# Issuing two of four lag loads from ACT's queue in an eight-core mixer and MLP kernel

## Chip, cores and metric

The kernel runs on the 8 cores of one Trainium2 chip, four cores to a die. Each core works on its own rows and reads its own copy of the inputs; the cores exchange nothing. The metric is the device time of the slowest core in microseconds. The profile is of one execution; its page is that of the slowest core.

## What is computed

The input x has 8 sequences of 256 rows of 512 numbers. First a gated mixer: context channels serve as keys and values, the outer product of 8 channels with each other is convolved along the sequence axis of 512 with a learned filter per head (32 heads, `ssm_kernel`) plus a skip factor `D`, and is contracted with the normalised x. Then a gated stack of six MLP blocks of 512 to 2048 to 512 with a residual and, between blocks, a layer norm.

```python
kv = einsum('bhil,bhjl->bijhl', k, v)
y = irfft(rfft(kv, n=2*L) * rfft(ssm_kernel, n=2*L), n=2*L)[..., :L]
out = einsum('bijhl,bhil->bjhl', y + kv * D, q)

for i in range(6):
    x = gelu(x @ W1[i].T + B1[i]) @ W2[i].T + B2[i] + x
    if i < 5: x = layernorm(x) * LN_G[i] + LN_B[i]

x = x + tanh(g_xattn) * mixer(ctx, ctx, layernorm(x), ssm_kernel, D)
x = x + tanh(g_ffn) * mlp(layernorm(x))
```

## The kernel before

Each core has two tiles A and B of 128 rows by 512 and four heads, two for each tile. The convolution is done as matmuls: for each head a lag matrix (`lags[:, h, :]`, 128 x 512) is loaded from the filter `taps` so that row p begins p elements further on; 128 rows of 2 KB are read from some 2.5 KB of memory. VectorE (DVE) adds the head's skip factor onto one diagonal of it (`add_skip`, L961), and TensorE (PE) multiplies it with products of context columns (`pairs`; `conv`, L551).

Every engine runs its own list in order, and semaphores tie the lists together. What bears on the start is this.

- SP (SyncE) issues nearly all loads, in the order written in L469 to L487: context A, x[A], lags 0, x[B], lags 1, context B, lags 2, lags 3 (each 256 KB), then weights (512 KB each). Each of the first eight has a semaphore of its own.
- ACT (ScalarE) first issues two tiny loads on its own queue, the gates (L791) and the skip factors (L793), then runs a first activation that loads its table (L796), and then waits for the turned context (L696).
- PE runs 5 warm-up matmuls (`keep_warm`, L641, two passes each in the trace), turns context A (L515), spreads the row of gates and skip factors over 128 partitions (L647, which waits for both tiny loads), runs 10 more warm-up matmuls and starts the first convolution (L551), which waits for lags 0 with its skip (`lags_ready`) and the first near products.
- DVE begins with the statistics of x[A] (L951), then forms the far and the first near products from the turned context (L371, L380), adds the skip to lags 0 (L961, waits for the load and for ACT's scaled diagonal, L786), and goes on with further near products and the normalisation of x[A]. Lags 1 gets its skip after the statistics of x[B].

The functions of the mixer after that, and the six MLP layers, whose matmuls are ordered by hand in `steps`, are not touched.

Of the kernel before, what the change touches and what calls it, by code (L numbers as in the profile page):

```python
# [17 lines left out]
P = 128  # L18
# [13 lines left out]
def flat(ap):  # L32
    return ap.rearrange("p a n -> p (a n)")


def mixer_mlp_kernel(nc, x, ctx_in, gates, taps, skip, w1, w2, bias1, bias2, gamma, beta, gamma_cols, beta_cols, out):
    NT, _, D = x.shape
    NL, NQ = w1.shape[0], w1.shape[1]
    HEADS = taps.shape[0]
# [16 lines left out]
    def plain(L):  # L56

        return 6 if L == 0 else 3
# [98 lines left out]
    def plain_down(L, t, X):  # L157

        return L == 0 and X == A and t < plain(0)

    def lo_engine(L, t, who):
        return "pool" if who == A and t > 0 else "dve"
# [33 lines left out]
    with ExitStack() as ctx:  # L196
        def sb(name, shape, dt=F32, scope=ctx):
            return scope.enter_context(nc.sbuf_tensor(name, shape, dt))

        def sem(name):  # L200
            return ctx.enter_context(nc.semaphore(name))
# [32 lines left out]
        with ExitStack() as scope:  # L234
# [5 lines left out]
            lags = sb("lags", [P, HEADS, D], F32, scope)  # L240
# [33 lines left out]
        def split_views(item):  # L274

            name, L, p = item
            raw = raw_pair(name, L, p)
            if name == "w1":
                s = w1_slot[item]
                return raw, w1_hi[:, s], w1_lo[:, s]  # L280
            (hi, at), (lo, _) = w2_half("hi", 2 * p), w2_half("lo", 2 * p)
            return raw, hi[:, at:at + 2, :], lo[:, at:at + 2, :]
# [18 lines left out]
        dma_lags = [sem(f"dma_lags{h}") for h in range(HEADS)]  # L301
# [62 lines left out]
        def norm_no(L, X):  # L364
            return 2 * L + X + 1
# [40 lines left out]
        def wait_split(eng, item):  # L406
            eng.wait_ge(w_lo_ready, lo_no[item])

        def hidden_lo(eng, L, t, who):
# [6 lines left out]
            else:  # L416
                full = ps[:, h_bank(n), 2 * P:2 * P + wide]
            eng.tensor_tensor(h_lo[:, t, c], full, h_hi[:, t, c].bitcast(F32), ALU.subtract  # L418
                              ).then_inc(h_ready[lo_engine(L, t, who)], 1)

        block = ctx.enter_context(nc.Block())


        @block.sync
        def _(sp):
            def load_pair(name, L, p):

                turn, place = divmod(NPAIR * L + p, len(places_of[name]))
                if turn:
                    pL, pp = divmod(NPAIR * L + p - len(places_of[name]), NPAIR)  # L430
                    if name == "w1" and 2 * pp < plain(pL):
                        sp.wait_ge(up_done, up_no[pL, min(2 * pp + 1, plain(pL) - 1), B])
                    if name == "w1" and 2 * pp + 1 >= plain(pL):
                        wait_split(sp, (name, pL, pp))
                    if name == "w2":
                        wait_split(sp, (name, pL, pp))
                        if plain_down(pL, 2 * pp, A):
                            sp.wait_ge(down_done, down_no[pL, min(2 * pp + 1, plain(pL) - 1), A])
                elif place >= 4:
                    sp.wait_ge(y1_ready, NT)  # L440
                source = {"w1": w1, "w2": w2}[name][L, p // 2]
                sp.dma_start(flat(places_of[name][place]), source[:, (p % 2) * 2 * D:(p % 2 + 1) * 2 * D]
                             ).then_inc(dma_w[name][place], 16)

            def load_w1(L, *pairs):
                for p in pairs:
                    load_pair("w1", L, p)

            def load_w2(L, *pairs):
                for p in pairs:  # L450
                    load_pair("w2", L, p)

            def across(table, L):
                row = table[L:L + 1]
                return bass.AP(tensor=row.tensor, offset=row.offset, ap=[[0, P], [1, D]])

            def load_vectors(L):
                if L:
                    sp.wait_ge(base_ready, norm_no(L - 1, B))
                    sp.dma_start(vec_gamma[:], across(gamma, L - 1)).then_inc(dma_vec, 16)  # L460
                    sp.dma_start(vec_beta[:], across(beta, L - 1)).then_inc(dma_vec, 16)
                sp.dma_start(vec_b2[:], across(bias2, L)).then_inc(dma_vec, 16)

            def load_lags(h):

                sp.dma_start(lags[:, h, :], bass.AP(tensor=taps.tensor, offset=h * taps.shape[1] + 1,
                                                    ap=[[1, P], [1, D]])).then_inc(dma_lags[h], 16)

            sp.dma_start(ca[:, A, :], ctx_in[A]).then_inc(dma_c[A], 16)  # L469
            sp.dma_start(y1[:, A, :], x[A]).then_inc(dma_x[A], 16)  # L470
            load_lags(0)
            sp.dma_start(y1[:, B, :], x[B]).then_inc(dma_x[B], 16)
            load_lags(1)
            sp.dma_start(ca[:, B, :], ctx_in[B]).then_inc(dma_c[B], 16)
            load_lags(2)
            load_lags(3)
            load_w2(0, 0, 1)
            load_w2(0, 2, 3)
            sp.dma_start(b1[:], bias1).then_inc(dma_b1, 16)
            load_vectors(0)  # L480
            load_w1(0, 0, 1, 2, 3)
            sp.dma_start(g_cols[:], gamma_cols).then_inc(dma_const, 16)
            sp.dma_start(b_cols[:], beta_cols).then_inc(dma_const, 16)
            load_w1(0, 4)
            load_w2(0, 4)
            load_w1(0, 5)
            load_w2(0, 5, 6)  # L487
            for L in range(NL):
                load_w1(L, 6, 7)
                load_w2(L, 7)  # L490
                if L < NL - 1:
                    load_w1(L + 1, 0, 1)
                    load_w2(L + 1, 0, 1)
                    load_vectors(L + 1)
                    load_w1(L + 1, 2, 3)
                    load_w2(L + 1, 2)
                    load_w1(L + 1, 4)
                    load_w2(L + 1, 3)
                    load_w1(L + 1, 5)
                    load_w2(L + 1, 4, 5, 6)  # L500
            sp.wait_ge(fin_ready, 2)
            sp.dma_start(out[A], base[:, A, :]).then_inc(dma_out, 16)
            sp.wait_ge(fin_ready, 3)
            sp.dma_start(out[B][:, 0:D // 2], base[:, B, 0:D // 2]).then_inc(dma_out, 16)
            sp.wait_ge(dma_out, 16 * (NT + 1))
# [185 lines left out]
        def _(act):  # L691
# [12 lines left out]
            def squares(T, h):  # L704

                act.wait_ge(cT_ready, T + 1)
                at = (T * LC * 2 + h) * NB * WRAP
                act.activation(free_view(pairs, (2 * T + h) * LC * PAIRS, [[PAIRS, LC], [R, NB], [1, R]]),
                               free_view(cT, at, [[2 * NB * WRAP, LC], [WRAP, NB], [1, R]]), ACT.Square
                               ).then_inc(squares_ready, 1)  # L710
# [10 lines left out]
            def split_hi(item):  # L721

                name, L, p = item
                act.wait_ge(*arrived(name, L, p))
                if name == "w1":
                    n = w1_items.index(item)
                    if n >= W1_SLOTS:
                        _, pL, pp = w1_items[n - W1_SLOTS]
                        act.wait_ge(up_done, up_no[pL, 2 * pp + 1, BOTH])
                    elif n == 0:  # L730
                        act.wait_ge(y1_ready, NT)
                elif L:
                    act.wait_ge(down_done, max(down_no[L - 1, 2 * p + i, X] for i in (0, 1) for X in (A, B)))
                elif p >= NPAIR // 2:
                    act.wait_ge(y1_ready, NT)
                raw, hi, _ = split_views(item)
                act.activation(flat(hi), flat(raw), ACT.Copy).then_inc(w_hi_ready, 1)  # L737
# [41 lines left out]
            def spread_gate_and_skip():  # L779
# [5 lines left out]
                for h in range(HEADS):  # L785
                    act.activation(anti_skip[:, h, :], anti[:], ACT.Identity, scale=gate_skip[:, 2 + h:3 + h]  # L786
                                   ).then_inc(anti_skip_ready, 1)
                    if h == 0:
                        squares(A, 1)

            act.dma_start(row[:, 0:2], bass.AP(tensor=gates.tensor, offset=0, ap=[[0, 1], [1, 2]])  # L791
                          ).then_inc(dma_row, 16)
            act.dma_start(row[:, 2:2 + HEADS], bass.AP(tensor=skip.tensor, offset=0, ap=[[0, 1], [1, HEADS]])  # L793
                          ).then_inc(dma_row, 16)
            act.wait_ge(const_ready, 1)
            act.activation(table_first[:], half_power[:], ACT.Tanh)  # L796
            spread_context(A)
# [390 lines left out]
```

## Time and profile before

| | us |
|---|---|
| three runs: median | 342.79 |
| three runs: lowest, highest | 325.41, 342.86 |
| profiled execution: its own time | 324.71 |
| profiled execution: span of the slowest core (core 2) | 322.8 |
| spans of the eight cores | 319.9 to 322.8 |
| PE busy on core 2 | 314.0 (97%) |
| DVE, ACT, POOL busy on core 2 | 221.1, 192.1, 122.1 |

The span runs from the first to the last instruction of a core. Busy time of PE is modelled, as matmuls are pipelined. In a row of the timeline stand start, duration, engine, line, operation and tiles, and in brackets how long the engine was idle before and what ended that idle time; an engine name with a q is its queue of issued transfers. A row with x10 or x20 merges that many instructions, and its duration is that of them all.

### The profile page before, as it was taken

How to read it: one execution, taken by the hardware profiler on the slowest of the kernel's cores; microseconds unless marked ns; L12 is line 12 of the kernel's file. 1: busy time of each engine (PE TensorE's matmuls, PEld its weight loads, DVE VectorE, ACT ScalarE, POOL GpSimd, SP SyncE). 2: the span in 40 equal slices, each digit the busy share in tenths (PEclk: the TensorE clock that was granted, in tenths of full speed). 3: DMA queues.
4: the chain of work that ended last, by engine and by line, in shares of the span. 5: the costliest groups of instructions: out<-in, count | busy, mean ns of one | idle time of the engine just before them, and what ended most of it. 6: DMA issues, size and time to landing. Idle time of an engine off the chain costs nothing.

```text
span 322.8 us, 5638 instructions; the slowest of 8 cores (319.9 to 322.8 us)
## 1 busy us (share of the span) xinstructions
PE 314.0 (97%) x2006; PEld 277.4 (86%) x2006; DVE 221.1 (68%) x424; ACT 192.1 (60%) x373; POOL 122.1 (38%) x185
## 2 busy tenths in 40 slices
PE   7989999997999999999999999999999999999996
PEld 7867869996889998899998899998899988899984
DVE  2996978756669964679863679754599645699521
ACT  4453227856279972379871499761599840799420
POOL 2493660000398000596001594003692003899100
PEclk9999999999999999999999999999999999999999
DMA  6993049999628999238999059996079893060001
GB/s 150 301 264 110 0 76 266 251 344 297 232 50 191 260 280 255 109 106 142 314 278 286 18 143 193 255 317 233 3 178 268 297 259 140 14 186 2 0 2 65
DMA packets 18176, 57.59 MB, mean 178 GB/s; under 512 B 2404, under 2 KB 2660, under 8 KB 18148
## 3 DMA queue, kind: packets, MB, share of 16 engines
q1 hardware_dynamic: 18000, 57.09, 63.0%
q8 instruction: 17, 0.28, 0.3%
q14 instruction: 11, 0.09, 0.2%
q10 hardware_dynamic: 148, 0.13, 0.1%
HBM read 56.69 MB, written 0.52 MB: 177 GB/s over the span
## 4 chain that ended last, share of the span: by engine, by line
PE 89%; DMA 5%; DVE 3%; ACT 1%; issue 0%; POOL 0%; DVEq 0%; POOLq 0%
PE ps L634 13%; PE ps L636 13%; PE ps L635 13%; PE ps L597 11%; PE ps L609 9%; PE ps L611 9%; PE ps L610 9%; DMA w_raw<-w 5%; PE ps L551 5%; PE ps L641 2%; PE ps L575 2%; PE ps L618 2%; DVE w_lo_a L403 1%; DVE h_lo L418 0%; DVE w_lo L403 0%
## 5 line engine op out<-in xcount | busy, mean ns | idle before, releaser
L609 PE MATMUL ps<-xT_hi,w_hi 128*128 128x256 f32 x300 | 83.2, 277 | 0.0
L611 PE MATMUL ps<-xT_hi,w_lo 128*128 128x256 f32 x300 | 83.2, 277 | 0.0
L610 PE MATMUL ps<-xT_lo,w_hi 128*128 128x256 f32 x300 | 83.1, 277 | 0.0
L757 ACT ACTIVATE h_hi<-ps,b 128x256 fp32r<-128x256 f32 (+1 forms) x111 | 49.4, 445 | 43.8 <-PE ps L611 32.9
L859 POOL TENSOR_SCALAR var_eps<-mv 128x1 f32<-128x1 f32 x12 | 2.6, 217 | 158.0 <-DVE mv L1030 158.0
L609 PEld LDWEIGHTS ps<-xT_hi,w_hi 128*128 128x128 f32 x300 | 56.3, 188 | 3.4
L610 PEld LDWEIGHTS ps<-xT_lo,w_hi 128*128 128x128 f32 x300 | 56.4, 188 | 2.9
L418 DVE TENSOR_TENSOR h_lo<-ps,h_hi 128x256 fp32r<-128x256 f32 (+1 forms) x101 | 38.5, 384 | 29.3 <-ACT ps L758 29.1
L611 PEld LDWEIGHTS ps<-xT_hi,w_lo 128*128 128x128 f32 x300 | 56.3, 188 | 0.0
L758 ACT ACTIVATE ps<-ps,b 128x256 f32<-128x256 f32 (+1 forms) x101 | 42.9, 425 | 0.0
L634 PE MATMUL ps<-w_hi_b,h_hi 128*128 128x512 f32 x96 | 38.2, 398 | 1.9 <-DVE h_lo L418 1.9
L636 PE MATMUL ps<-w_hi_b,h_lo 128*128 128x512 f32 x96 | 37.8, 394 | 0.0
L635 PE MATMUL ps<-w_lo_b,h_hi 128*128 128x512 f32 x96 | 37.6, 392 | 0.0
L634 PE MATMUL ps<-w_hi_a,h_hi 128*128 128x512 f32 x90 | 37.3, 414 | 0.0
L403 DVE TENSOR_TENSOR w_lo<-w_raw,w_hi 128x1024 fp32r<-128x1024 f32 x26 | 32.6, 1253 | 5.5 <-ACT w_hi L737 5.4
L635 PE MATMUL ps<-w_lo_a,h_hi 128*128 128x512 f32 x90 | 35.6, 396 | 0.0
L636 PE MATMUL ps<-w_hi_a,h_lo 128*128 128x512 f32 x90 | 35.4, 393 | 0.0
L890 POOL TENSOR_TENSOR base<-base,vec_both 128x128 f32<-128x128 f32 x40 | 34.2, 885 | 0.8
L770 ACT ACTIVATE xT_full<-ps,b_cols,g_cols 128x128 f32<-128x128 f32 x20 | 8.1, 454 | 43.7 <-PE ps L575 43.7
L597 PEld LDWEIGHTS ps<-xT_full,w_raw 128*128 128x128 f32 x240 | 28.4, 192 | 2.9 <-issue 2.3
L403 DVE TENSOR_TENSOR w_lo_a<-w_raw,w_hi_a 128x1024 fp32r<-128x1024 f32 x20 | 25.5, 1277 | 7.0 <-ACT w_hi_a L737 6.5
L884 POOL TENSOR_TENSOR base<-xn,vec_both 128x128 f32<-128x128 f32 x40 | 29.3, 762 | 0.1
(104 smaller groups left out, 552.5 us busy)
## 6 DMA issues: line engine op xcount, KB each, us to landing
w_raw<-w SPq DMA_DIRECT2D x71, 512.0 KB, 13.8
w_raw_late<-w SPq DMA_DIRECT2D x25, 512.0 KB, 11.1
vec_b<-bias SPq DMA_DIRECT2D x6, 256.0 KB, 12.5
vec_both<-gamma SPq DMA_DIRECT2D x5, 256.0 KB, 10.1
vec_both<-beta SPq DMA_DIRECT2D x5, 256.0 KB, 10.0
lags<-taps SPq DMA_DIRECT2D x4, 256.0 KB, 8.9
ca<-ctx_in SPq DMA_DIRECT2D x2, 256.0 KB, 6.1
y<-x SPq DMA_DIRECT2D x2, 256.0 KB, 5.9
```

What stands on the lines that cost most here:

```text
L403: eng.tensor_tensor(flat(lo), flat(raw), flat(hi).bitcast(F32), ALU.subtract).then_inc(w_lo_ready, 1)
L418: eng.tensor_tensor(h_lo[:, t, c], full, h_hi[:, t, c].bitcast(F32), ALU.subtract).then_inc(h_ready[lo_engine(L, t, who)], 1)
L597: last = pe.matmul(ps[:, bank, 0:P], raw_pair("w1", L, t // 2)[:, t % 2, c * P:(c + 1) * P], xT_full[:, c, cols(who)], start=(c == 0), sto ...
L609: pe.matmul(acc_h, hi, xT_hi[:, c, :], start=(c == 0), stop=False)
L610: pe.matmul(acc_h, hi, xT_lo[:, c, :], start=False, stop=False)
L611: last = pe.matmul(acc_h, lo, xT_hi[:, c, :], start=False, stop=(c == LC - 1))
L634: pe.matmul(acc, h_hi[:, t, rows], hi, start=(t == 0), stop=False)
L635: pe.matmul(acc, h_hi[:, t, rows], lo, start=False, stop=False)
L636: pe.matmul(acc, h_lo[:, t, rows], hi, start=False, stop=(t == NH - 1)).then_inc(down_done, 1)
L757: act.activation(h_hi[:, t, c], source, ACT.Gelu, bias=bias)
L758: act.activation(into, source, ACT.Gelu, bias=bias).then_inc(gelu_done, 1)
L890: last = pool.tensor_tensor(into, into, vec_beta[:, part], ALU.add)
```

## The change

`load_lags` moves out of SP's block and takes the issuing engine as an argument. ACT issues lags 0 as its first instruction and lags 1 after its two tiny loads. SP no longer issues these two; its other loads keep their order. Semaphores and consumers are the same.

```diff
+        def load_lags(eng, h):
+
+            eng.dma_start(lags[:, h, :], bass.AP(tensor=taps.tensor, offset=h * taps.shape[1] + 1,
+                                                 ap=[[1, P], [1, D]])).then_inc(dma_lags[h], 16)
+
...
             sp.dma_start(ca[:, A, :], ctx_in[A]).then_inc(dma_c[A], 16)
             sp.dma_start(y1[:, A, :], x[A]).then_inc(dma_x[A], 16)
-            load_lags(0)
             sp.dma_start(y1[:, B, :], x[B]).then_inc(dma_x[B], 16)
-            load_lags(1)
             sp.dma_start(ca[:, B, :], ctx_in[B]).then_inc(dma_c[B], 16)
-            load_lags(2)
-            load_lags(3)
+            load_lags(sp, 2)
+            load_lags(sp, 3)
...
+            load_lags(act, 0)
             act.dma_start(row[:, 0:2], bass.AP(tensor=gates.tensor, offset=0, ap=[[0, 1], [1, 2]])
                           ).then_inc(dma_row, 16)
             act.dma_start(row[:, 2:2 + HEADS], bass.AP(tensor=skip.tensor, offset=0, ap=[[0, 1], [1, HEADS]])
                           ).then_inc(dma_row, 16)
+            load_lags(act, 1)
             act.wait_ge(const_ready, 1)
             act.activation(table_first[:], half_power[:], ACT.Tanh)
```

## Rows read from the trace of the kernel before

**Rows 1.** The page, part 4: chain that ended last, share by engine.

```profile
PE 89%; DMA 5%; DVE 3%; ACT 1%; issue 0%; POOL 0%; DVEq 0%; POOLq 0%
```

**Rows 2.** Spans and mean granted TensorE clock of three of the cores.

```profile
core 0: 321.9 us, clock 0.999
core 1: 320.5 us, clock 1.000
core 2: 322.8 us, clock 0.998
```

**Rows 3.** Timeline of core 2, its first 13 us.

```profile
0.73 0.38 SPq L469 DMA_DIRECT2D ca<-ctx_in  x1
0.74 0.52 ACTq L791 DMA_DIRECT2D row<-gates  x1
...
1.16 0.42 SPq L470 DMA_DIRECT2D y<-x  x1
1.28 0.23 ACTq L793 DMA_DIRECT2D row<-skip  x1
...
1.63 0.44 SPq L466 DMA_DIRECT2D lags<-taps  x1
...
1.68 2.50 PE L641 MATMUL ps<-ident 128*128 128x128 f32 x10 [1.68 <-POOL ident L916]
2.11 0.43 SPq L472 DMA_DIRECT2D y<-x  x1
...
3.97 1.06 PE L515 MATMUL ps<-ident,ca 128*128 128x128 f32 x4
...
4.96 0.59 PE L647 MATMUL ps<-row,ones_row 1*128 1x6 f32 x2
5.07 0.87 ACT L696 ACTIVATE cT<-ps 128x512 f32<-128x512 f32 x2 [2.03 <-PE ps L515]
...
5.48 3.59 PE L641 MATMUL ps<-ident 128*128 128x128 f32 x20
...
5.61 0.69 DVE L951 BATCH_NORM_STATS2 st<-y 128x6 f32<-128x512 f32 x1 [5.61 <-DMA y<-x]
...
6.83 0.42 DVE L380 TENSOR_TENSOR pairs<-cT 128x256 f32<-128x256 f32 x1
...
8.02 0.29 DVE L961 TENSOR_TENSOR lags<-anti_skip,lags 128x128 f32<-128x128 f32 x1 [0.77 <-DMA lags<-taps]
...
8.91 2.11 PE L551 MATMUL ps<-pairs,lags 128*128 128x288 f32 x8
...
12.21 0.31 DVE L961 TENSOR_TENSOR lags<-anti_skip,lags 128x128 f32<-128x128 f32 x1
```

**Rows 4.** Tiles ca, y and lags on core 2, in this order: issue to landing.

```profile
DMA to landing us min/median/max: 2.7/6.1/9.4
...
DMA to landing us min/median/max: 4.4/5.9/7.3
...
DMA to landing us min/median/max: 6.4/8.9/9.8
```

**Rows 5.** Timeline of core 1: second warm-up, add of lags 0, first convolution.

```profile
5.29 2.50 PE L641 MATMUL ps<-ident 128*128 128x128 f32 x20
...
8.34 0.29 DVE L961 TENSOR_TENSOR lags<-anti_skip,lags 128x128 f32<-128x128 f32 x1 [1.73 <-DMA lags<-taps]
...
8.69 2.21 PE L551 MATMUL ps<-pairs,lags 128*128 128x288 f32 x8 [0.90 <-DVE lags L961]
```

**Rows 6.** Timeline of core 0: second warm-up, first convolution.

```profile
5.53 4.64 PE L641 MATMUL ps<-ident 128*128 128x128 f32 x20
...
9.96 2.38 PE L551 MATMUL ps<-pairs,lags 128*128 128x288 f32 x8
```

**Rows 7.** Window 1.7 to 10 us, core 2; last: clock, DMA share, GB/s.

```profile
1.70:10.00 8.30, 8.30 (x41) 7.74 (x42) 3.48 (x13) 4.50 (x11) 1.15 (x3) 1.00 0.90 209
```

**Rows 8.** Waits of PE on core 2: total, times, longest.

```profile
PE ps L634 <- DVE h_lo L418: 1.9, 1, 1.9
```

More of the change, by code:

```diff
@@ L462, in load_vectors @@
                 sp.dma_start(vec_b2[:], across(bias2, L)).then_inc(dma_vec, 16)
-            def load_lags(h):
-                sp.dma_start(lags[:, h, :], bass.AP(tensor=taps.tensor, offset=h * taps.shape[1] + 1,
-                                                    ap=[[1, P], [1, D]])).then_inc(dma_lags[h], 16)
             sp.dma_start(ca[:, A, :], ctx_in[A]).then_inc(dma_c[A], 16)
             sp.dma_start(y1[:, A, :], x[A]).then_inc(dma_x[A], 16)
-            load_lags(0)
             sp.dma_start(y1[:, B, :], x[B]).then_inc(dma_x[B], 16)
-            load_lags(1)
             sp.dma_start(ca[:, B, :], ctx_in[B]).then_inc(dma_c[B], 16)
-            load_lags(2)
-            load_lags(3)
+            load_lags(sp, 2)
+            load_lags(sp, 3)
             load_w2(0, 0, 1)
```

## The prediction

> **What bounds the kernel now.** I read the chain of work that ended last first: TensorE (PE) holds 89% of it [rows 1], so a change pays only where it moves an instruction on PE. Next the spans of the cores, because the time is that of the slowest one, core 2 with 322.8 us [rows 2]. The profiled execution took 324.71 us, 1.9 us more than that span. The median of the three runs shown, 342.79 us, is 18 us above it; the lowest of them, 325.41 us, is 0.7 us above it. My sum is made against 324.71 and holds for executions like that one.
>
> Then the timeline of the first 10 us of core 2 [rows 3], where all the moved work lies. SP issues context A, x[A], lags 0 and x[B] some 0.45 us apart. PE runs ten warm-up passes, turns the context (L515), spreads the row of gates and skips (L647), runs twenty more warm-up passes (L641), and starts the first convolution (L551) at 8.91. VectorE (DVE) does nothing until x[A] lands: its first instruction is the statistics of x[A] (L951) at 5.61. It ends its first near products at 7.25 (6.83 + 0.42) and then waits 0.77 us for lags 0, until 8.02; the add ends at 8.31. That wait is what the change reaches for.
>
> The landing times [rows 4] give the order of arrival on core 2: context A at 0.73 + 2.7 = 3.4, x[A] at 1.16 + 4.4 = 5.6, lags 0 at 1.63 + 6.4 = 8.0, x[B] at 2.11 + 7.3 = 9.4. I take the shortest or longest of each tile for its first or last transfer. So second place lands at 5.6, third at 8.0, fourth at 9.4.
>
> Was PE held by lags 0? On core 2 no: the add was over at 8.31, but the weight loads and passes of the warm-up ran to 9.07 (5.48 + 3.59). On core 1 yes: its twenty passes took 2.50 us and ended at 7.79, and PE then waited 0.90 us for the add, which ended at 8.63; the convolution began 0.06 us later [rows 5]. On core 0 the passes took 4.64 us and the convolution began at 9.96 [rows 6]. The granted clock is 1.00 in this stretch (the 2.4 GHz level) [rows 7], so I read the pace of the passes from their durations alone: 125 ns each on core 1, and 250 ns in the first ten on core 2.
>
> Does a later first convolution pass through to the end? Span minus its start is 321.9 - 9.96 = 311.9 on core 0 and 320.5 - 8.69 = 311.8 on core 1 [rows 2, 5, 6]: 1.3 us of later start came out as 1.4 us of span. On core 2 it is 313.9; 1.9 us of the excess is a single wait of PE for a hidden tile [rows 8], which this change does not touch. I therefore count a shift of the first convolution one for one.
>
> **The change part by part.**
>
> *SP loses two issues* of 0.44 and 0.43 us [rows 3]. x[B] and what follows are issued earlier, but x[A] and context A are not. SP's issues were ahead of their data by microseconds (x[A]: issue 1.16, landing 5.6), so I count 0. If the cover were gone it would be worth 0.87 us at most.
>
> *ACT gains two issues.* I price them like SP's, 0.44 us each. Lags 0 goes out near 0.74 in place of 1.63; the gate and skip loads move from 0.74 and 1.28 to about 1.2 and 1.7, and lags 1 follows near 2.0. ACT's table load and first activation come some 0.9 us later. They are hidden by the 2.03 us that ACT stood idle for the turned context before L696 [rows 3]; without that cover they would cost 0.9 us.
>
> *Lags 0 lands earlier.* It takes first or second place in place of third. This removes DVE's 0.77 us wait. On core 2 it frees nothing on PE, since the warm-up ended after the add; on core 1 it could free at most 8.69 - 7.79 = 0.90 us. Bounds of this part: 0 and -0.9 us; for the slowest core, 0.
>
> *x[A] lands later.* From 1.7 to 10 us the core's 16 DMA engines are busy nearly throughout, at a mean share of 0.90 [rows 7], so 256 KB put ahead of x[A] push it back. SP's queue does not hold ACT's queue up: the skip values, issued on ACT at 1.28, were in use at 4.96, while x[A], issued on SP at 1.16, landed only at 5.61 [rows 3]. So lags 0 and context A will be served side by side, and x[A] becomes third of the large transfers; or fourth, as far as lags 1, issued on ACT before lags 0 is done, is served beside it. The trace of before has no two large transfers on two queues, so I bound the landing: below, 5.6 + 1.4 = 7.0, if the 2.4 us from second to third place belong to the first microseconds and not to the bytes (the next step, to x[B], took 1.4); third place, 8.0; fourth place, 9.4. I take 8.4, third place and a little of the fourth, because lags 1 reaches its queue while x[A] waits in the other.
>
> The Trainium skill (DMA: Bandwidth & Descriptors, section "Issuing engines are not separate DMA queues") says that loads issued by different engines run on the same 16 DMA engines and interleave, and that spreading them saves only issue time. By that rule the change saves the 0.87 us of issue on SP, which is hidden, and hands x[A]'s place to lags 0; the skip values that overtook x[A] agree with it, and the sum is the one below.
>
> From x[A] to the convolution: statistics, far and near products took 7.25 - 5.61 = 1.64 us, the add of the skip 0.29, the start on PE 0.06 [rows 3, 5], together 1.99 us. With x[A] at 8.4 the convolution starts at 10.4 on core 2, that is 10.4 - 8.91 = 1.5 us later. With 8.0 and 9.4 it is 1.1 and 2.5 us; with 7.0 it is 0.1.
>
> *Context A lands later too,* by sharing with lags 0. At the landing of second place, 5.6, the turn would start 1.4 us later than now (4.18, where the first ten passes end [rows 3]). Turn 0.85 (from 4.18 to 3.97 + 1.06 = 5.03), row 0.52 (to 4.96 + 0.59 = 5.55) and twenty passes 3.59 follow: 5.6 + 0.85 + 0.52 + 3.59 = 10.6. PE's own chain and DVE's thus arrive within 0.2 us of each other, so I do not add them: whichever is last sets about 10.4. Lower bound: context A keeps 3.4 (nothing lost); upper bound: third place, 8.0, giving 13.0.
>
> *The row of gates and skips* now stands behind lags 0 in ACT's queue. What is queued behind it is everything on PE: L647 waits for it in order, then the twenty passes and the first convolution; on ACT the skip tiles, and with them DVE's add. Lags 0 in second place lands at 5.6, and L647 would be due at 5.6 + 0.85 = 6.45: 0.85 us of cover. If lags 0 landed in third place, 8.0, the row would cost 1.55 us more on PE.
>
> *Lags 1* was added at 12.21, 2.8 us after fourth place landed, without a wait of DVE [rows 3]; 0.
>
> Sum: 0 (SP) + 0 (ACT) + 0 (lags wait on the slowest core) + 1.5 (x[A], context A) = +1.5 us; 324.71 + 1.5 = 326.2 us.
>
> **The rivals.**
>
> *Faster: x[A] is not displaced.* If the slow third place came from the first microseconds and not from the bytes, lags 0 rides beside context A and x[A] lands between 5.6 and 7.0. The point that decides is 8.91 - 1.99 = 6.9 on core 2. Then cores like core 1 gain up to 0.9 us and core 2 gains nothing as long as its warm-up ends at 9.07; with the faster passes of core 1 it would. Time 323.8 to 324.7 us. For it: x[B] took only 1.4 us after lags 0. Against it: the busy DMA windows.
>
> *Slower than forecast: PE's chain is held.* Context A is dragged along with lags 0, or the row waits behind it, to between second and third place, (5.6 + 8.0) / 2 = 6.8. PE, out of passes at 4.18, stands idle, and the twenty passes then end at 6.8 + 0.85 + 0.52 + 3.59 = 11.8: +2.9 us, 327.6 us. It decides from a landing later than about 5.6. For it: everything on PE is in order behind L515 and L647. Against it: context A stays first in its own queue.
>
> *Nothing happens:* the transfers arrive as now, lags 0 no earlier and x[A] no later, 324.7 us. Against it: the skip values that overtook x[A].
>
> **How the numbers follow.** Forecast 0.48 (own range 325.6 to 327.2, from +1.1 to +2.5), held PE chain 0.22, faster 0.18, nothing 0.09; 0.03 for something larger. The range must reach into the faster case and most of the slower one: 324.0 to 328.2 leaves out about 2 in 10. Two per cent, 6.5 us, is about what a measurement of this kernel can tell from no change. To lose it, the convolution would have to start after 15.4; third place gives 13.0 at most. To gain it, most of the 8.91 us ahead of the convolution would have to go. So same 0.96, slower 0.03, faster 0.01.
>
> **What would show it.** In the profile after: DVE's first instruction (L951) near 8.4 in place of 5.61, with a wait for x[A]; no wait of DVE for lags; the landing of the lags' first transfer well under 6.4 us and that of x[A] over 6; the first L551 near 10.4 on core 2; and span minus its start again near 312 to 314. L951 before 6.9 proves the displacement wrong. A long idle of PE before L515 or L647 shows the held chain. L551 later with the same span would prove the one-for-one shift wrong.

## The result and the profile after

The changed kernel is 1.0% slower: the ratio of its time to that of the kernel before is 1.0102, with a 95% interval of 1.007 to 1.0135. The three runs behind it took 327.59, 328.10 and 328.50 us; the profiled one is the first of them, 2.9 us above the profiled 324.71 us of before. (The medians of all runs, 337.71 and 342.72 us, mix in executions in which some cores ran at a lower granted clock; the ratio leaves these out, and of e1, e12 and e13, whose profiles are of such executions, only the first 14 us are read below, in which the clock had not yet fallen.) The forecast was 326.2 us, half of the loss that came: x[A] came as late as forecast on the mean, but the step for context A, with the row and the passes behind it, was sized too small.

The slowest core is now core 7. Spans of the changed kernel, two of the eight cores, and the chain of work that ended last on the page:

```profile
core 2: 323.1 us, clock 1.000
...
core 7: 325.7 us, clock 1.000
```

```profile
PE 94%; DMA 2%; DVE 1%; issue 0%; ACTq 0%; ACT 0%; DVEq 0%
...
PE ps L632 13%; PE ps L634 13%; PE ps L633 13%; PE ps L595 12%; PE ps L607 11%; PE ps L609 11%; PE ps L608 11%; PE ps L549 5%; DMA row<-skip 2%; PE ps L573 2%; PE ps L616 2%; PE ps L639 2%; PE ps L561 0%; PE ps L521 0%; ACT qT L694 0%
```

PE's share rose from 89 to 94% [rows 1], and a new piece stands in the chain: the load of the skip factors, 2% of the span, a transfer of a few bytes. (PE's lines are two lower than before: the warm-up is L639, the turn L513, the row L645, the convolution L549.)

Timeline of core 7 of the changed kernel, the rows that answer to [rows 3]:

```profile
0.73 0.38 SPq L469 DMA_DIRECT2D ca<-ctx_in  x1
0.74 0.41 ACTq L423 DMA_DIRECT2D lags<-taps  x1
...
1.16 0.42 SPq L470 DMA_DIRECT2D y<-x  x1
1.18 0.59 ACTq L790 DMA_DIRECT2D row<-gates  x1
...
1.68 2.50 PE L639 MATMUL ps<-ident 128*128 128x128 f32 x10 [1.68 <-POOL ident L916]
1.79 0.23 ACTq L792 DMA_DIRECT2D row<-skip  x1
...
6.75 1.12 PE L513 MATMUL ps<-ident,ca 128*128 128x128 f32 x4 [2.56 <-DMA ca<-ctx_in]
...
9.21 0.69 DVE L951 BATCH_NORM_STATS2 st<-y 128x6 f32<-128x512 f32 x1 [9.21 <-DMA y<-x]
...
9.46 0.56 PE L645 MATMUL ps<-row,ones_row 1*128 1x6 f32 x2 [1.59 <-DMA row<-skip]
...
9.95 4.14 PE L639 MATMUL ps<-ident 128*128 128x128 f32 x20
...
10.78 0.29 DVE L961 TENSOR_TENSOR lags<-anti_skip,lags 128x128 f32<-128x128 f32 x1
...
13.93 2.11 PE L549 MATMUL ps<-pairs,lags 128*128 128x288 f32 x8
```

DVE's first instruction, L951, starts at 9.21 where it stood at 5.61 on core 2 before; x[A] is late, as forecast, and lags 0 is no longer waited for. But DVE's add is over at 11.07 and the convolution starts only at 13.93. What holds it is PE's own list: idle for 2.56 us until context A lands, idle again for 1.59 us until the skip factors land, and then twenty warm-up passes of 4.14 us.

Issue to landing of the tiles ca, y and lags on core 7 of the changed kernel, in this order, answering to [rows 4]:

```profile
DMA to landing us min/median/max: 6.0/8.0/10.1
...
DMA to landing us min/median/max: 8.0/8.6/9.2
...
DMA to landing us min/median/max: 7.0/10.1/11.1
```

Context A lands at 0.73 + 6.0 = 6.7, x[A] at 1.16 + 8.0 = 9.2, lags 0 at 0.74 + 7.0 = 7.7. Lags 0 was issued 0.9 us earlier and gained 0.3 us against the 8.0 of core 2 before; the two loads that were ahead of it paid 3 us and more.

Worked out for each core in this way, here are the landing times and the start of the first convolution, as means of the eight cores, and the latest start among them. The experiments below stand in the same table. Times in us; "pace" is the duration of the twenty warm-up passes behind the row.

| kernel | context A | x[A] | lags 0 | pace | first conv., mean | latest | time |
|---|---|---|---|---|---|---|---|
| before | 3.7 | 4.8 | 8.0 | 3.0 | 8.7 | 10.0 | 1 |
| changed | 6.4 | 8.3 | 7.3 | 4.3 | 12.4 | 13.9 | 1.0102 |
| e1 lags 0 alone on ACT | 5.9 | 8.5 | 7.3 | 4.1 | 11.9 | 12.6 | 327.8 against 324.0 |
| e2 lags 1 alone on ACT | 3.7 | 5.0 | 9.2 | 3.3 | 9.9 | 10.5 | 326.1 against 324.0 |
| e10 row first, then lags (e3 again) | 3.7 | 4.6 | 8.1 | 3.2 | 9.1 | 10.3 | 1.0016 |
| e4 changed, lags 0 from whole rows | 5.1 | 6.3 | 5.6 | 3.8 | 10.4 | 12.1 | 325.8 against 324.0 |
| e5 lags 0 first on SP | 7.3 | 8.1 | 6.5 | 4.1 | 12.8 | 14.0 | 1.0141 |
| e6 lags 0 second on SP | 3.6 | 8.0 | 7.1 | 3.2 | 9.9 | 10.4 | 1.0124, wide |
| e7 changed, no second warm-up | 6.0 | 8.4 | 7.2 | none | 10.3 | 11.0 | 1.0128 |
| e8 before, lags 0 from whole rows | 3.8 | 4.7 | 6.7 | 3.2 | 8.6 | 10.1 | 1.0016 |
| e9 changed, longer first warm-up | 6.3 | 8.2 | 7.2 | 2.7 | 10.6 | 12.5 | 1.0081 |
| e11 gates, lags 0, skips | 3.8 | 6.9 | 7.9 | 3.9 | 11.4 | 13.3 | 1.0078 |

Span minus the start of the first convolution is 311.7 to 312.2 us on every core of the changed kernel, as on cores 0 and 1 before (311.9, 311.8). The whole loss therefore lies ahead of the first convolution, and its latest start sets the time: 13.93 + 311.8 = 325.7. The 1.9 us that core 2 lost before at the hidden tile [rows 8] did not come again, so core 2 itself grew by only 0.3 us (322.8 to 323.1) although its convolution starts 2.4 us later (11.29 against 8.91).

### The profile page after: what moved, and what is told of

The parts are those of the page before. It is cut to its first block, busy times and chain, and to the rows that moved or that the text cites. A ratio compares the mean times of both kernels' runs of the same rounds, so it can differ in the third digit from the quotient of the medians.

```text
span 325.7 us, 5638 instructions; the slowest of 8 cores (323.0 to 325.7 us)
## 1 busy us (share of the span) xinstructions
PE 314.6 (97%) x2006; PEld 277.8 (85%) x2006; DVE 220.8 (68%) x424; ACT 192.3 (59%) x373; POOL 122.1 (37%) x185
## 4 chain that ended last, share of the span: by engine, by line
PE 94%; DMA 2%; DVE 1%; issue 0%; ACTq 0%; ACT 0%; DVEq 0%
PE ps L632 13%; PE ps L634 13%; PE ps L633 13%; PE ps L595 12%; PE ps L607 11%; PE ps L609 11%; PE ps L608 11%; PE ps L549 5%; DMA row<-skip 2%; PE ps L573 2%; PE ps L616 2%; PE ps L639 2%; PE ps L561 0%; PE ps L521 0%; ACT qT L694 0%
## 5 line engine op out<-in xcount | busy, mean ns | idle before, releaser
L634 PE MATMUL ps<-w_hi_b,h_lo 128*128 128x512 f32 x96 | 37.8, 394 | 0.0
L633 PE MATMUL ps<-w_lo_b,h_hi 128*128 128x512 f32 x96 | 37.6, 391 | 0.0
L633 PE MATMUL ps<-w_lo_a,h_hi 128*128 128x512 f32 x90 | 35.6, 395 | 0.0
L634 PE MATMUL ps<-w_hi_a,h_lo 128*128 128x512 f32 x90 | 35.4, 394 | 0.0
L595 PE MATMUL ps<-xT_full,w_raw 128*128 128x128 f32 x240 | 29.3, 277 | 0.0
```

Source lines behind the costliest of these rows:

```text
L595: last = pe.matmul(ps[:, bank, 0:P], raw_pair("w1", L, t // 2)[:, t % 2, c * P:(c + 1) * P], xT_full[:, c, cols(who)], start=(c == 0), sto ...
L633: pe.matmul(acc, h_hi[:, t, rows], lo, start=False, stop=False)
L634: pe.matmul(acc, h_lo[:, t, rows], hi, start=False, stop=(t == NH - 1)).then_inc(down_done, 1)
```

## Experiments

Theories: lags 0 beside context A holds back context A and the row of gates and skips, and with them all of PE; against it, that lags 1 beside x[A] costs, that two queues as such do, or that only the late x[A] does. The times of e1 to e4 rest on one execution each (three of e1) against one of before and so have no interval; the landing times carry the argument.

**e1: lags 0 alone on ACT.**

```diff
             sp.dma_start(y1[:, B, :], x[B]).then_inc(dma_x[B], 16)
+            load_lags(sp, 1)
...
-            load_lags(act, 1)
```

> Only lags 0 on ACT's queue, ahead of the gates and skips; lags 1 back on SP behind x[B]. Theory 1 (lags 0 beside context A holds back context A and the row, and PE's chain behind them): context A still lands near 6.4 us in place of 3.7 (means of the cores after and before), the first convolution starts near 12 us, time +0.8 to +1.2%. Theory 2 (lags 1 beside x[A] is what costs): context A lands by 4.5 us, the first convolution starts by 10 us, time within 0.4% of before.

Measured: 327.49, 327.82 and 328.22 us against 323.97, +1.2% at the middle one. Context A lands at 5.5 to 6.6 and the convolution starts at 11.9 on the mean. Lags 0 alone makes the loss of the change; theory 1 holds.

**e2: lags 1 alone on ACT.**

```diff
             sp.dma_start(y1[:, A, :], x[A]).then_inc(dma_x[A], 16)
+            load_lags(sp, 0)
...
-            load_lags(act, 0)
```

> Only lags 1 on ACT's queue, behind the gates and skips; lags 0 back on SP behind x[A]. Theory 1 (lags 0 beside context A costs): context A lands near 3.7 us as before, x[A] perhaps 1 us later, time within 0.4% of before. Theory 2 (lags 1 costs): x[A] lands at 7 us or later, the first convolution starts past 10.5 us on most cores, time +0.8% or more.

Measured: 326.10 us against 323.97, +0.7%. Context A and x[A] land as before (3.7 and 5.0), as theory 1 said, but its time missed: lags 0, now sharing with lags 1, lands at 9.2 in place of 8.0, and the convolution starts 1.2 us later for it. Not all of the +0.7% is that start: the slowest cores, 1 and 6 (324.3 and 324.2 us), also waited 1.7 and 2.1 us at L633 for the hidden tile that core 2 waited for before [rows 8]; by the latest start alone the slowest core would end near 322.3 (10.5 + 311.8). Lags 1 is not free by itself. In the change, where lags 0 is ahead of it, e1 shows no part of the loss that would be its own.

**e3 and e10: gates and skips first, then lags 0 and 1.**

```diff
-            load_lags(act, 0)
             act.dma_start(row[:, 0:2], ...
             act.dma_start(row[:, 2:2 + HEADS], ...
+            load_lags(act, 0)
             load_lags(act, 1)
```

> As the change, but ACT issues the gates and skips first and lags 0 and lags 1 behind them. Theory 1a (the slowest core is made by the row that stands behind lags 0): the row is there before the turned context on every core, PE waits at the row for nothing (it waited 1.6 us on core 7 and 0.6 on core 3 after the change), time +0.4 to +0.7%. Theory 1b (context A beside lags 0 makes the loss, the row only adds to it on some cores): context A still lands near 6 us, time +0.7 to +1.0%.

> The same kernel as e3_row_first, once more, for an interval on its time. Theory: with lags 0 issued 1.0 us later, behind the gates and skips, context A and x[A] land as before (near 3.6 and 4.4 us), lags 0 near 8.3 us, the first convolution starts near 8.8 us, time within 0.4% of before. Rival: the first look was a lucky one, context A lands past 4.5 us on some cores and the time is +0.4% or more.

Measured: e3 323.93 us against 323.97; e10 1.0016, interval 0.9989 to 1.0043. Neither theory of e3 foresaw that: I had expected context A near 6 us, and it landed at 3.6 (e10: 3.7). Two tiny loads ahead of lags 0, 0.8 us of issue (1.50 against 0.74), undo the whole loss. Timeline of core 1 of e10:

```profile
1.25 0.22 ACTq L791 DMA_DIRECT2D row<-skip  x1
...
1.50 0.88 ACTq L423 DMA_DIRECT2D lags<-taps  x2
...
3.98 1.06 PE L513 MATMUL ps<-ident,ca 128*128 128x128 f32 x4
...
4.97 0.58 PE L645 MATMUL ps<-row,ones_row 1*128 1x6 f32 x2
...
5.48 2.50 PE L639 MATMUL ps<-ident 128*128 128x128 f32 x20
...
7.81 2.11 PE L549 MATMUL ps<-pairs,lags 128*128 128x288 f32 x8
```

Context A and x[A] go out ahead of lags 0 and are not touched. Nor is anything gained on the mean: lags 0 lands at 8.1, as late as from its old place on SP.

**e11: gates, lags 0, skips.**

```diff
-            load_lags(act, 0)
             act.dma_start(row[:, 0:2], ...
+            load_lags(act, 0)
             act.dma_start(row[:, 2:2 + HEADS], ...
             load_lags(act, 1)
```

> As the change, but lags 0 is issued by ACT behind the gates and ahead of the skips, near 1.27 us, so half way between the change (0.74) and e3_row_first (near 1.75). Theory order (what has been issued before lags 0 goes out ahead of it): context A, issued at 0.73, lands by 4.5 us; x[A], issued at 1.16, lands near 6 us; the skips land behind lags 0, at 6 us or later, and PE waits for them on most cores; the first convolution starts near 10 us, time +0.3 to +0.8%. Rival (any overlap with lags 0 holds back all of context A): context A lands near 6 us, time +0.8% or more.

Measured: 1.0078, interval 1.0047 to 1.0109. Half a microsecond between the issues is enough for context A (3.8), and x[A] lands at 6.9. But the skip factors stand behind lags 0, and PE waited for them 0.8 to 3.3 us on all eight cores. Core 3 of e11:

```profile
1.25 0.36 ACTq L423 DMA_DIRECT2D lags<-taps  x1
...
1.64 0.39 ACTq L792 DMA_DIRECT2D row<-skip  x1
...
3.97 1.06 PE L513 MATMUL ps<-ident,ca 128*128 128x128 f32 x4
...
8.30 0.35 PE L645 MATMUL ps<-row,ones_row 1*128 1x6 f32 x2 [3.27 <-DMA row<-skip]
...
8.59 4.13 PE L639 MATMUL ps<-ident 128*128 128x128 f32 x20
...
12.55 2.11 PE L549 MATMUL ps<-pairs,lags 128*128 128x288 f32 x8
```

PE was ready for the row at 5.0 and got it at 8.30; the twenty passes behind that idle time took 4.13 us. DVE's add was over at 9.2 on the mean, so DVE would have let the convolution start near 9.3; it started at 11.4. A load of a few bytes behind 256 KB is enough for about three quarters of the loss (0.78 of 1.02%).

**e5 and e6: lags 0 first, and second, on SP's queue; ACT issues only gates and skips.**

```diff
+            load_lags(sp, 0)        # e5
             sp.dma_start(ca[:, A, :], ctx_in[A]).then_inc(dma_c[A], 16)
+            load_lags(sp, 0)        # e6
             sp.dma_start(y1[:, A, :], x[A]).then_inc(dma_x[A], 16)
             sp.dma_start(y1[:, B, :], x[B]).then_inc(dma_x[B], 16)
+            load_lags(sp, 1)        # both
```

> No load on ACT but the gates and skips; on SP's queue lags 0 is first, ahead of context A. Theory place (what counts is that lags 0 is ahead of or beside context A, not that two queues are used): context A lands near 6 us or later, x[A] near 7 us, the first convolution starts near 11.5 us, the row never waits; time +0.7 to +1.1%. Theory queues (sharing between two queues is the harm, one queue finishes lags 0 and then context A in order): context A lands by 5 us, the first convolution starts by 10 us, time within 0.4% of before.

Measured: 1.0141, interval 1.0079 to 1.0204. One queue is no better than two: context A lands at 7.3, and PE waits for it up to 3.86 us. Core 5 of e5:

```profile
0.73 0.37 SPq L423 DMA_DIRECT2D lags<-taps  x1
...
1.15 0.42 SPq L470 DMA_DIRECT2D ca<-ctx_in  x1
...
8.04 1.11 PE L515 MATMUL ps<-ident,ca 128*128 128x128 f32 x4 [3.86 <-DMA ca<-ctx_in]
```

The place ahead of context A does the harm, not the second queue. And lags 0, first of all transfers, still lands 5.7 us after its issue (6.46 - 0.73), where context A in that place took 3.0 (3.7 - 0.73): this transfer itself takes longer than another of 256 KB.

> No load on ACT but the gates and skips; on SP's queue lags 0 stands between context A and x[A], so that only x[A] is displaced. By the prediction's step for x[A] alone: context A lands near 3.7 us as before, x[A] near 8 us, lags 0 near 6.5 to 8 us, DVE's statistics of x[A] begin when it lands and the first convolution starts 2.0 us later, near 10.3 us; time +0.3 to +0.6%. Rival (context A and the passes behind it are the whole loss, DVE has room): the first convolution starts by 9.2 us, time within 0.2% of before.

Measured: x[A] lands at 8.0, context A at 3.6, and the convolution starts at 9.9, which is 1.9 after x[A]. Core 7 of e6:

```profile
1.16 0.42 SPq L423 DMA_DIRECT2D lags<-taps  x1
...
1.63 0.42 SPq L471 DMA_DIRECT2D y<-x  x1
...
3.99 1.11 PE L515 MATMUL ps<-ident,ca 128*128 128x128 f32 x4
...
5.55 4.64 PE L641 MATMUL ps<-ident 128*128 128x128 f32 x20
...
8.54 0.69 DVE L951 BATCH_NORM_STATS2 st<-y 128x6 f32<-128x512 f32 x1 [8.54 <-DMA y<-x]
...
10.09 0.28 DVE L961 TENSOR_TENSOR lags<-anti_skip,lags 128x128 f32<-128x128 f32 x1
...
10.43 2.21 PE L551 MATMUL ps<-pairs,lags 128*128 128x288 f32 x8 [0.24 <-DVE lags L961]
```

This is the prediction's step for x[A] by itself, and it holds: +1.3 us on the mean start (9.9 against 8.7). The time, 1.0124 with an interval of 1.0007 to 1.0241, is larger than that start explains: its slowest cores, 3 and 4, lost 2.1 and 1.8 us later, waiting at L634 for the hidden tile of [rows 8], and ran the window from 60 to 90 us at a granted clock of 0.94 in place of 1.00; core 7, with the latest start, ended at 322.3. Its other two runs, too, had one or two cores that lost so much (longest spans 326.1 and 325.8 us, the median core near 322); why is open. By its latest start alone the slowest core would end near 322.2 (10.4 + 311.8), against 321.8 by the latest start of before (10.0).

**e4 and e8: lags 0 loaded from the 128 whole rows of x[B],** in the change (e4) and in the kernel before (e8).

```diff
+            if h == 0:
+                eng.dma_start(lags[:, h, :], x[B]).then_inc(dma_lags[h], 16)
+                return
```

> As the change, but lags 0 is loaded from the 128 separate rows of x[B] (256 KB, none read twice in this load) in place of 128 shifted views of one 2.5 KB stretch; the numbers of the first head are then not the reference's. Theory H (the overlapping rows of the filter are slow to read and drag context A along): context A lands by 5.2 us and x[A] by 6.5 us, the first convolution starts by 10.5 us, time within 0.5% of before. Theory S (any 256 KB beside context A costs as much): context A still lands near 6.4 us, time +0.8 to +1.2%.

> The kernel before with lags 0 loaded from the 128 separate rows of x[B], at its old place on SP's queue; the numbers of the first head are then not the reference's. Theory H (the overlapping rows are slow to read): lags 0 lands by 6.5 us in place of 8.0, DVE does not wait for it, cores whose warm-up passes were fast start the convolution near 7.8 to 8.0 us. Theory S (the third place costs that much whatever is read): lags 0 lands near 8 us. Time in both within 0.3% of before, as the slowest core was bound by its passes.

Measured: e8 1.0016 (0.9981 to 1.0052), lags 0 at 6.7 in place of 8.0; e4 325.78 us against 323.97, +0.6%, context A at 5.1 in place of 6.4, x[A] at 6.3 in place of 8.3, convolution at 10.4 in place of 12.4. Both theories of e4 hold in part: by the means, 256 KB in whole rows beside context A cost it 1.4 us (3.7 to 5.1), and that these are the rows of lags 0 costs another 1.3. But the mean of e4 is of two kinds of cores. Issue to landing of the tile ca in e4, on core 2 and on core 5 (its shortest is context A):

```profile
DMA to landing us min/median/max: 3.4/5.5/7.5
...
DMA to landing us min/median/max: 5.7/7.6/9.6
```

On the even cores context A landed at 4.1 (6.7 in the change), on the odd ones at 6.1 (6.2 in the change). So on half of the cores whole rows held it as much as lags 0 does, and the 1.3 us is what the other half gained. That e4 comes out at +0.6%, close to the forecast of +0.5% (1.5 of 324.7), does not confirm the forecast's steps: x[A] landed at 6.3, not at 8.4, and the start at 10.4 was set by PE's passes (DVE's add was over at 8.3).

**e12 and e13: which property of the rows.** In the kernel before, lags 0 from separate rows that begin one element behind a boundary (e12), and as 128 copies of one row on a boundary (e13).

```diff
+                sp.dma_start(lags[:, h, :], bass.AP(tensor=x.tensor, offset=64 * D + 1, ap=[[D, P], [1, D]]) ...   # e12
+                sp.dma_start(lags[:, h, :], bass.AP(tensor=taps.tensor, offset=0, ap=[[0, P], [1, D]]) ...         # e13
```

> The kernel before with lags 0, at its old place, loaded from 128 separate rows that each begin one element behind a row boundary (from the middle of x on); the numbers of the first head are then not the reference's. Theory overlap (lags 0 is slow because its 128 rows are views of one 2.5 KB stretch): lags 0 lands near 6.7 us as with whole rows, 2.0 us behind x[A]. Theory shift (it is slow because its rows do not begin on a boundary): it lands near 8.0 us, 3.2 us behind x[A].

> The kernel before with lags 0, at its old place, loaded as 128 copies of one row that begins on a boundary; the numbers of the first head are then not the reference's. Theory overlap (many rows from one short stretch of memory): lags 0 lands near 8.0 us or later, 3.2 us or more behind x[A]. Theory shift (rows off a boundary): it lands near 6.7 us, 2.0 us behind x[A].

Measured, one profiled execution each, means of the cores: e12 lags 0 at 6.5, 1.8 behind x[A]; e13 at 7.8, 3.0 behind x[A]. Before it is 3.2, with whole rows (e8) 2.0. Issue to landing of the tile lags on core 2 of e8, e12 and e13 (the shortest is lags 0, issued at 1.64; before it is 6.4 [rows 4]):

```profile
DMA to landing us min/median/max: 5.3/8.0/10.2
...
DMA to landing us min/median/max: 5.0/9.5/10.9
...
DMA to landing us min/median/max: 6.8/7.9/10.8
```

So rows off a boundary are not what is slow. Many rows out of one short stretch of memory are, in the kernel before and in e13; but both of these read `taps`, and both quick loads read `x`. No run reads one short stretch of `x`, so that it is the overlap and not the place of `taps` in memory is likely, not shown.

**e7: the change without the second warm-up.**

```diff
-            keep_warm(10)
             conv(A, 0, 0)
```

> The change without the ten warm-up matmuls ahead of the first convolution (their results are not used). Theory passes (the twenty slow passes behind the late context are the last to end): the first convolution starts with DVE's add, near 10.5 us in place of 12.4 (means of the cores), its matmuls run at the slower pace at first, and the time lies 0.2 to 0.5% under the change, near +0.6% against before. Rival (the slow pace is only handed on to the convolution's matmuls): the convolution starts earlier but span minus start grows by as much, time near +1.0% against before.

Measured: 1.0128, interval 1.0071 to 1.0185: no better than the change. The rival of this run is right. Core 7 of e7:

```profile
9.24 0.56 PE L645 MATMUL ps<-row,ones_row 1*128 1x6 f32 x2 [1.55 <-DMA row<-skip]
...
10.71 0.28 DVE L960 TENSOR_TENSOR lags<-anti_skip,lags 128x128 f32<-128x128 f32 x1
...
11.05 4.21 PE L549 MATMUL ps<-pairs,lags 128*128 128x288 f32 x8 [1.24 <-DVE lags L960]
```

The convolution starts 0.06 us after the add, 2.9 us earlier than in the change, but its first eight passes take 4.21 us in place of 2.11, and span minus start is 313.3 to 314.6 in place of 312. The slow pace is handed on from the warm-up to the convolution.

**e9: the change with a longer first warm-up.**

```diff
-            keep_warm(5)
+            keep_warm(10)
             turn_context(A)
```

> The change with ten warm-up matmuls (twenty passes) in place of five ahead of the turned context, so that PE is not idle while context A is late; the ten behind it stay. Theory pace (PE stood idle 1.5 to 3.2 us ahead of the late context, and so the twenty passes behind it run at 230 ns in place of 125): context A lands near 6.4 us as in the change, the passes behind it take near 2.6 us in place of 4.3, the first convolution starts near 10.4 us, where DVE's add lets it, the slowest core loses some 2 us less, time near +0.5% against before. Rival (the slow passes have nothing to do with the idle time): they still take near 4.3 us, the convolution starts near 12.4 us or later, time +1.0% or more.

Measured: 1.0081, interval 1.005 to 1.0112; the twenty passes behind the context take 2.50 us on seven of the eight cores (mean 2.7), and the convolution starts at 10.6. Core 1, and core 5, the exception:

```profile
1.68 4.46 PE L639 MATMUL ps<-ident 128*128 128x128 f32 x20 [1.68 <-POOL ident L916]
...
5.98 0.60 PE L513 MATMUL ps<-ident,ca 128*128 128x128 f32 x4
...
6.83 2.50 PE L639 MATMUL ps<-ident 128*128 128x128 f32 x20
...
9.59 2.21 PE L549 MATMUL ps<-pairs,lags 128*128 128x288 f32 x8 [0.26 <-DVE lags L961]
```

```profile
6.08 0.66 PE L513 MATMUL ps<-ident,ca 128*128 128x128 f32 x4 [0.41 <-DMA ca<-ctx_in]
...
8.30 0.56 PE L645 MATMUL ps<-row,ones_row 1*128 1x6 f32 x2 [1.57 <-DMA row<-skip]
...
8.79 3.85 PE L639 MATMUL ps<-ident 128*128 128x128 f32 x20
...
12.47 2.11 PE L549 MATMUL ps<-pairs,lags 128*128 128x288 f32 x8
```

Two stretches of the same core 5 (from, to, length, busy time of PE, PEld, DVE, ACT and POOL, granted clock, DMA share, GB/s):

```profile
6.00:8.20 2.20, 0.66 (x4) 0.42 (x4) 0.00 (x0) 0.87 (x2) 0.00 (x0) 1.00 1.05 274
8.20:11.70 3.50, 3.40 (x16) 3.41 (x17) 3.33 (x12) 2.26 (x7) 0.97 (x2) 0.51 0.99 284
```

On core 1 PE has work until context A is there, the passes run at 125 ns, and the convolution waits for DVE's add, not for PE. Core 5 waited 0.41 us for the context and 1.57 for the skips; its granted clock, after a stretch in which PE was busy for 0.66 of 2.20 us, fell from 1.00 to 0.51, near the lower of its two levels (1.2 GHz), and its passes took 3.85 us. So what PE does ahead of the passes sets their pace, and with more work there the mean start falls by 1.8 us, to 10.6. That idle time alone makes them slow is not shown: e9 adds ten matmuls and takes idle time away at once, core 2 of e9 was idle for 1.30 us ahead of its turn and still took 2.50, and core 0 of the kernel before took 4.64 with no idle time at all [rows 6]. In the change the ten passes ahead of the idle time were at the slow pace already (2.50 us for ten). The time falls less than the mean start, because core 5 sets it in the profiled execution (324.3 us). I had expected +0.5% and got +0.8%: the late row was left in.

## Why the prediction came out as it did

*SP's two issues, ACT's two issues: 0.* ACT's later table load stayed hidden: ACT's idle time ahead of L694 is 2.9 to 4.7 us on every core.

*Lags 0 earlier: 0 on the slowest core.* It landed 0.7 us earlier on the mean (8.0 to 7.3), and DVE no longer waits for it. Nothing was gained.

*x[A] at 8.4.* Measured 8.3 on the mean (7.2 to 9.3), and the convolution may follow 1.9 to 2.0 us later (e6). This step holds on the mean: DVE's add ends at 10.16, so DVE allows a start near 10.2, against my 10.4. A little of the 8.4 is luck: I took it over 8.0 because of lags 1, but with lags 1 back on SP (e1) x[A] lands as late (8.5).

*Context A in second place at 5.6, and 10.6 at the end of PE's list.* This is the step that failed. On core 7, which sets the time, the passes ended at 14.09: the turn began at 6.75 in place of 5.6 (1.15 us), the row was waited for (1.59), the passes took 4.14 in place of 3.59 (0.55), and turn and row took some 0.2 us more. For context A I priced the second place by the landing of x[A] there, as if 256 KB were 256 KB. It landed at 6.4 on the mean, within my upper bound of 8.0 but not at the value that I took. Lags 0 is the slower transfer: in the very first place it took 5.7 us where context A took 3.0 (e5), and at its old place whole rows bring it in at 6.7 in place of 8.0 (e8). How much of context A's delay comes from that is open: in e4 whole rows changed it on the even cores alone.

*Twenty passes at 3.59.* They took 4.3 on the mean, 4.6 on four cores. I copied the duration from core 2 before, where PE had not been idle ahead of them. In the change PE stood idle 1.5 to 3.2 us before the turn; my own sum had 1.4 us of that (5.6 against 4.18), and the rival 2.6, both with the old pace. By e9 the pace is worth up to 1.8 us of the mean start.

*The row, with 0.85 us of cover.* On six cores it was covered; on cores 7 and 3 it was not, and PE waited 1.59 and 0.56 us. That my bound for this was 1.55 us is luck: it put lags 0 at 8.0 and the row right behind it, while on core 7 lags 0 landed at 7.7, the row was in use only at 9.46, and the turn ahead of it was late as well (6.75 + 1.12 = 7.87). Some 0.9 us of the wait counts in the time, as core 0, without any, started the convolution at 13.04 against 13.93.

*Lags 1: 0.* In the change no cost of its own is seen (e1); as a rule it is wrong, since alone it cost 1.2 us (e2).

*The sum on core 2.* I added to the core that was slowest before. Core 2 owed 1.9 us of its span to a wait at a hidden tile, and its own convolution started at 8.91 only. That wait, which I had said the change does not touch, is gone on every core of the changed kernel. The core that counts is the one with the latest start, and which that is changed. So two errors partly cancel in the time: its start came 3.5 us later than my 10.4, and 2.1 us less followed it (311.8 against 313.9), which leaves the 1.4 us by which 327.59 lies above 326.2.

The rival of the held PE chain, 0.22, priced at 327.6 us by a landing of context A near 6.8, is what happened in its mechanism: 6.7 on core 7. That its price was met, 327.6 to 328.5 us, is in part luck by the same two errors: it has the passes end at 11.8, and on core 7 they ended at 14.09.

The Trainium skill (DMA: Bandwidth & Descriptors, section "Queues, rings and completion order") says that each DMA engine goes round robin between the queues it has work for, a packet at a time. The trace of the change agrees with it: issued within 0.01 us of each other on two queues, context A and lags 0 land at 6.4 and 7.3. But e11 does not follow from such turns alone: lags 0, issued on the other queue half a microsecond behind context A, left context A at 3.8. Why half a microsecond is enough no run shows. And a second queue is not needed: in e5 one queue held context A back until 7.3.

## What to carry to other kernels

Moving a load to another engine's queue is a change of order among all loads in flight: ask what it is now ahead of or beside, and price the displaced load by a row of the very transfer that is now ahead, not by its bytes. Keep tiny loads that an in-order engine waits for ahead of bulk loads on their queue. And when a wait moves to TensorE, price what follows it at the slower pace that its rows show (4.64 against 2.50 us for the same twenty passes), not at the pace of one core that did not wait.

## What the runs showed that I had not expected

- 256 KB of `taps` read as 128 overlapping views of 2.5 KB land 3.2 us behind the transfer ahead; 128 copies of one row of `taps` 3.0; separate rows of `x`, on or off a boundary, 2.0 and 1.8.
- Half a microsecond between two issues decides when context A lands: lags 0 issued at 0.74 puts context A (issued at 0.73) at 6.4, issued at 1.25 at 3.8.
- In e4 context A landed at 4.0 to 4.3 on cores 0, 2, 4 and 6 and at 5.9 to 6.5 on cores 1, 3, 5 and 7. No run tried why.
- The profile gives the granted clock as 1.00 (the 2.4 GHz level) in the first microseconds while the same twenty passes take 2.50 or 4.64 us; the pace there has to be read from durations. Later in the span the two agree: 0.51 on core 5 of e9, with passes of 3.85 us.
